# Scan stage with a quarter of the C products on GpSimd, memory stage with its steps cut up and reordered

## What was changed

In the scan stage, the product of state and C goes to GpSimd in each fourth step (`by_pool`). For these steps ScalarE copies the C bank from PSUM to SBUF (`take_c`), GpSimd multiplies two steps behind its own `w`, and TensorE adds the product three steps behind instead of one; `h` and `hc` get four buffers instead of two. The small transfers of B and C terms are issued by chunk, and the first spread waits for the three of chunk 0 only. ScalarE's first activation waits for three of GpSimd's first five instructions instead of all five. In the memory stage, W is cut into four parts that alternate with four parts of qk0, the projections v and proj and the products ga into two parts each, and the `PERIOD` is reordered; ScalarE's and VectorE's parts of the qk steps (f0 to f3) and VectorE's part of ga (gm) have places of their own. The number of matmuls stays the same.

```diff
-        h, hc, ysb = sb("states", [P, 2, CH]), sb("states_c", [P, 2, CH]), sb("yT", [P, CH])
+        h, hc, csb, ysb = sb("states", [P, 4, CH]), sb("states_c", [P, 4, CH]), sb("c_copy", [P, CH]), sb("yT", [P, CH])
...
+        c_taken, hcp_ready = sem("c_taken"), sem("hc_ready_pool")
+        by_pool = lambda s: s % 4 == 3
+        pooled = lambda n: n // 4
+        kept = lambda n: n - pooled(n)
+        weighed = lambda s: (hcp_ready, pooled(s + 1)) if by_pool(s) else (hc_ready, kept(s + 1))
+        order_of_adds = sorted(range(NS), key=lambda s: s + (3 if by_pool(s) else 1) - by_pool(s) / 2)
+        adds_until = lambda s: order_of_adds.index(s) + 1
...
+            def weigh_state(s):
+
+                pool.wait_ge(h_ready, s + 1)
+                pool.wait_ge(c_taken, pooled(s + 1))
+                if s >= 4:
+                    pool.wait_ge(added, adds_until(s - 4))
+                pool.tensor_tensor(hc[:, s % 4, :], h[:, s % 4, :], csb[:, :], ALU.mult).then_inc(hcp_ready, 1)
...
                 pool.tensor_tensor(w[:, s % SLOTS, :], inv[:, s % SLOTS, :], u[:, chunk(c)], ALU.mult).then_inc(w_ready, 1)
+                if s >= 2 and by_pool(s - 2):
+                    weigh_state(s - 2)
...
+            weigh_state(NS - 1)
...
+            def move(c, j, done):
+                sp.dma_start(bc3[32 * j:32 * j + 32, chunk(c)], terms[32 * c:32 * c + 32, j, :]).then_inc(done, 16)
+
             for j in range(3):
                 sp.wait_ge(split, j + 1)
-                for c in range(NC):
-                    sp.dma_start(bc3[32 * j:32 * j + 32, chunk(c)], terms[32 * c:32 * c + 32, j, :]).then_inc(moved, 16)
-            sp.wait_ge(moved, 16 * 3 * NC)
+                move(0, j, first_moved)
+            for c in range(1, NC):
+                for j in range(3):
+                    move(c, j, moved)
+            sp.wait_ge(moved, 16 * 3 * (NC - 1))
...
-            act.wait_ge(made, 5)
+            act.wait_ge(made, 3)
...
+            def take_c(s):
+
+                act.wait_ge(cb_done, s + 1)
+                reused(act, hcp_ready, pooled(s + 1) - 1)
+                act.activation(csb[:, :], cb[:, s % 2, :], ACT.Copy).then_inc(c_taken, 1)
...
                 factors(s)
+                if s and by_pool(s - 1):
+                    take_c(s - 1)
...
-                dve.tensor_tensor_scan(h[:, s % 2, :], ab[:, s % SLOTS, :], bb[:, s % BANKS, :], 0.0, ALU.mult, ALU.add).then_inc(h_ready, 1)
+                if s >= 4 and by_pool(s - 4):
+                    dve.wait_ge(hcp_ready, pooled(s - 3))
+                dve.tensor_tensor_scan(h[:, s % 4, :], ab[:, s % SLOTS, :], bb[:, s % BANKS, :], 0.0, ALU.mult, ALU.add).then_inc(h_ready, 1)
                 if s < NS - 1:
                     weigh(s + 1)
-                dve.wait_ge(h_ready, s + 1)
-                dve.wait_ge(cb_done, s + 1)
-                reused(dve, added, s - 1)
-                dve.tensor_tensor(hc[:, s % 2, :], h[:, s % 2, :], cb[:, s % 2, :], ALU.mult).then_inc(hc_ready, 1)
+                if not by_pool(s):
+                    dve.wait_ge(h_ready, s + 1)
+                    dve.wait_ge(cb_done, s + 1)
+                    if s >= 4:
+                        dve.wait_ge(added, adds_until(s - 4))
+                    dve.tensor_tensor(hc[:, s % 4, :], h[:, s % 4, :], cb[:, s % 2, :], ALU.mult).then_inc(hc_ready, 1)
...
             def spread_b(s):
+                if s == NSTATE:
+                    pe.wait_ge(moved, 16 * 3 * (NC - 1))
                 reused(pe, h_ready, s - BANKS + 1)
                 spread(bb[:, s % BANKS, :], s % NSTATE, s // NSTATE).then_inc(bb_done, 1)
 
             def spread_c(s):
-                reused(pe, hc_ready, s - 1)
+                if s >= 2:
+                    pe.wait_ge(c_taken, pooled(s - 1)) if by_pool(s - 2) else pe.wait_ge(*weighed(s - 2))
                 spread(cb[:, s % 2, :], s % NSTATE + NSTATE, s // NSTATE).then_inc(cb_done, 1)
 
             def add(s):
-                pe.wait_ge(hc_ready, s + 1)
-                pe.matmul(yp[:, s // NSTATE % 2, :], k.c["ident"], hc[:, s % 2, :], start=False, stop=s % NSTATE == NSTATE - 1).then_inc(added, 1)
+                pe.wait_ge(*weighed(s))
+                pe.matmul(yp[:, s // NSTATE % 2, :], k.c["ident"], hc[:, s % 4, :], start=False, stop=s % NSTATE == NSTATE - 1).then_inc(added, 1)
...
-            pe.wait_ge(moved, 16 * 3 * NC)
+            pe.wait_ge(first_moved, 16 * 3)
             spread_b(0)
             spread_b(1)
             for s in range(NS):
                 c, n = s // NSTATE, s % NSTATE
                 spread_c(s)
-                if s:
-                    add(s - 1)
+                for at in (s - 3, s - 1):
+                    if at >= 0 and by_pool(at) == (at == s - 3):
+                        add(at)
...
-        FRONT = ["qk0", "qk1", "qk2", "qk3", "v", "s1", "s2", "ga"]
+        FRONT = ["qk0a", "qk0b", "qk0c", "qk0d", "qk1", "qk2", "qk3", "f0", "f1", "f2", "f3", "va", "vb", "s1", "s2", "ga0", "ga1", "gm"]
         INVERT = ["g0", "y1", "t1", "z1", "y2", "t2", "z2", "y3", "t3", "z3", "y4", "t4", "z4"]
-        APPLY = ["W", "o", "proj"]
-
-        PERIOD = ["qk0", "W", "g0", "n", "qk1", "o", "qk2", "y1", "t1", "qk3", "z1", "proj", "y2", "t2", "v", "z2", "s1", "y3", "t3", "s2",
-                  "z3", "y4", "t4", "ga", "x", "z4"]
+        APPLY = ["W0", "W1", "W2", "W3", "W", "o", "pa", "pb"]
+
+        PERIOD = ["W0", "qk0a", "W1", "qk0b", "W2", "qk0c", "W3", "qk0d", "W", "qk1", "f0", "g0", "f1", "o", "qk2", "qk3", "y1", "t1", "f2", "pa",
+                  "z1", "f3", "pb", "y2", "t2", "va", "z2", "vb", "n", "y3", "t3", "s1", "z3", "s2", "ga0", "y4", "t4", "ga1", "gm", "z4", "x"]
...
                 pe.wait_ge(x_ready, i + 1)
                 reused(pe, bs_ready, i)
+                reused(pe, summed, i - 2)
...
+                    for a in part:
                         n = 4 * (g // 2) + a
                         mm = pe.matmul(F[:, g % 2, a * P:(a + 1) * P], w[:, n * P:(n + 1) * P], hT[:, :], start=True, stop=True)
-                    mm.then_inc(qk_done, 1)
+                    if part[-1] == 3:
+                        mm.then_inc(qk_done, 1)
...
+            def v(h):
+                def step(i, j):
+                    pe.wait_ge(rl_ready, 4 * i + 3 + h)
                     pe.matmul(F[:, h, :], hT[:, :], k.c["mv"][:, h * 512:(h + 1) * 512], start=True, stop=True)
-                pe.matmul(beta_p, hT[:, :], k.c["mbeta"], start=True, stop=True).then_inc(v_done, 1)
+                    if h:
+                        reused(pe, summed, i - 1)
+                        pe.matmul(beta_p, hT[:, :], k.c["mbeta"], start=True, stop=True).then_inc(v_done, 1)
+                return step
...
+            def ga(part):
+
+                def step(i, j):
+                    pe.wait_ge(r_ready, i + 1)
+                    for a in range(4 * part, 4 * part + 4):
+                        for q in range(NQ):
+                            for h in range(2):
+                                mm = pe.matmul(F[quad(q), h, a * 64:(a + 1) * 64], kq[half(h), a, 0, quad(q)], kq[half(h), a, :, quad(q)],
+                                               start=True, stop=True)
+                    if part:
+                        mm.then_inc(ga_done, 1)
+                return step
...
+            def apply(part):
+
+                def step(i, j):
+                    pe.wait_ge(X_ready, 5 * i + 5)
+                    for n in range(4 * part, 4 * part + 4):
+                        for q in range(NQ):
+                            mm = pe.matmul(Zp[quad(q), 32 * n:32 * n + 32], gq[quad(q), j, n, :], X[quad(q), j, n, :], start=True, stop=True)
+                    if part == 3:
+                        mm.then_inc(w_done, 1)
+                return step
...
+            def proj(part):
+                def step(i, j):
+                    pe.wait_ge(oT_ready, 2 * i + 2)
+                    for a in range(4 * part, 4 * part + 4):
+                        mm = pe.matmul(out_p, oT[:, a, :, :].rearrange("p q t -> p (q t)"), k.c["mo"][:, a * P:(a + 1) * P],
+                                       start=a == 0, stop=a == NP2 - 1)
+                    if part:
+                        mm.then_inc(p_done, 1)
+                return step
...
-            unrolled(dve, {"g0": g0, "s2": sums, "ga": ga, "W": apply, "proj": proj, **{f"qk{g}": qk(g) for g in range(4)},
+            unrolled(dve, {"g0": g0, "s2": sums, "gm": ga, "W": apply, "pb": proj, **{f"f{g}": qk(g) for g in range(4)},
```

More of the change, by code:

```diff
@@ L666, in scan_stage @@
         xn_ready, xn_turned, xnT0_ready, xnT_ready = sem("xn_ready"), sem("xn_turned"), sem("xnT0_ready"), sem("xnT_ready")
-        bc_done, split, moved = sem("bc_done"), sem("split"), sem("moved")
+        bc_done, split, first_moved, moved = sem("bc_done"), sem("split"), sem("first_moved"), sem("moved")
```

(35 more changed lines are left out.)

## The computation

```python
# scan stage: x is (32, 64, 128), 16 states per channel
def step(h, inp):
    a_t, bx_t, c_t = inp
    h = a_t * h + bx_t
    y_t = jnp.einsum('bdn,bn->bd', h, c_t)
    return (h, y_t)
...
y = jnp.moveaxis(ys, 0, 1) + D_skip * xn

# memory stage: 16 heads of 64; q, k = normalised elu + 1
def step(W, xs):
    qt, kt, vt, bt = xs
    v_old = jnp.einsum('bhij,bhj->bhi', W, kt)
    delta = bt * (vt - v_old)
    W = W + delta[..., :, None] * kt[..., None, :]
    out = jnp.einsum('bhij,bhj->bhi', W, qt)
    return (W, out)
...
attn_out = layer_out @ W_o
x = h + attn_out
```

## The kernel as it stood

| what | value |
| --- | --- |
| time, median of 3 runs | 1692.98 us |
| lowest and highest | 1682.97 and 1703.82 us |
| the profiled execution: time | 1694.13 us |
| the profiled execution: span of the trace | 1692.2 us |
| its mean granted TensorE clock | 0.889 of full speed |
| TensorE matmul (PE) busy | 1271.7 us (75%) |
| TensorE weight load (PEld) busy | 962.6 us (57%) |
| VectorE (DVE) busy | 1037.0 us (61%) |
| ScalarE (ACT) busy | 741.8 us (44%) |
| GpSimd (POOL) busy | 421.2 us (25%) |

### Its profile

One profiled execution on the slowest core, in us unless ns is written; L12 is line 12 of the kernel. 1 busy time (PEld: TensorE's weight loads), 2 busy tenths in 40 slices (PEclk: granted clock), 3 DMA queues, 4 the chain that ended last, 5 costly groups with the idle time before them and its releaser, 6 DMA issues. The chain is left out here.

```text
span 1692.2 us, 43917 instructions
## 1 busy us (share of the span) xinstructions
PE 1271.7 (75%) x18120; PEld 962.6 (57%) x18120; DVE 1037.0 (61%) x2316; ACT 741.8 (44%) x1416; POOL 421.2 (25%) x356
## 2 busy tenths in 40 slices
PE   1888847776675588778876388888888887479997
PEld 1777722223454477566665276777776776346664
DVE  1677759997786699746645345444444443456665
ACT  1565557662354477645635333434343431322221
POOL 1455425561000455424400212121111211100000
PEclk9999979897898699959979689989899996579999
DMA  5000000000000000000000100000000000000001
GB/s 206 14 17 14 1 10 1 1 0 1 1 0 1 19 17 17 2 1 2 2 1 7 44 3 4 3 3 3 3 3 3 3 3 3 1 15 19 19 19 34
DMA packets 21297, 21.98 MB, mean 13 GB/s; under 512 B 2768, under 2 KB 19840, under 8 KB 20608
## 3 DMA queue, kind: packets, MB, share of 16 engines
q1 hardware_dynamic: 21120, 19.42, 3.8%
HBM read 16.72 MB, written 2.10 MB: 11 GB/s over the span
## 5 line engine op out<-in xcount | busy, mean ns | idle before, releaser
L1842 PE MATMUL s_up<-s_xT,s_expert_weights 128*128 128x512 f32 x272 | 130.2, 602 | 3.5 <-DMA s_expert_weights<-in_experts_dram 3.5
L909 PE MATMUL b_y_bank<-b_states_c,all_pack_cst 128*128 128x512 f32 x128 | 84.7, 748 | 45.0 <-DVE b_states_c L866 44.8
L1586 DVE SCALAR_TENSOR_TENSOR m_features<-m_exp,m_relu 128x512 f32<-128x512 f32 x64 | 44.0, 688 | 119.3 <-ACT m_relu L1517 119.2
L1626 DVE TENSOR_TENSOR m_masked<-m_lower,all_pack_cst 128x1024 f32<-128x1024 f32 x64 | 78.3, 1224 | 62.7 <-PE m_lower L1448 62.7
L1536 ACT ACTIVATE m_inverse_T<-m_change 128x512 f32<-128x512 f32 x64 | 38.2, 598 | 158.0 <-PE m_change L1436 158.0
L1830 ACT ACTIVATE s_gates<-s_up,s_expert_weights 128x512 f32<-128x512 f32 x68 | 46.7, 687 | 133.5 <-PE s_up L1842 133.5
L1556 POOL TENSOR_TENSOR m_q_factors<-all_pack_cst,m_c 128x512 f32<-128x512 f32 x16 | 16.8, 1047 | 352.5 <-DVE m_c L1603 352.5
L1448 PE MATMUL m_lower<-m_inverse,m_k_products 32*128 32x64 f32 x2048 | 77.4, 289 | 32.2 <-ACT m_outT L1543 17.9
L694 POOL TENSOR_TENSOR b_inverse_u<-b_inverse,b_sqrt_delta_x 128x512 f32<-128x512 f32 x64 | 79.6, 1274 | 86.5 <-ACT b_inverse L755 86.5
L1448 PEld LDWEIGHTS m_lower<-m_inverse,m_k_products 32*128 32x128 f32 x2048 | 68.6, 199 | 42.8 <-issue 23.6
L1856 PEld LDWEIGHTS s_down<-s_down_weights,s_gated 128*128 128x128 f32 x544 | 71.3, 191 | 32.9 <-issue 31.8
(11 more groups left out here) (413 smaller groups left out, 3342.7 us busy)
## 6 DMA issues: line engine op xcount, KB each, us to landing
s_expert_weights<-in_experts_dram SPq DMA_DIRECT2D x17, 193.5 KB, 2.4
all_pack_w_e<-in_w_e_dram SPq DMA_DIRECT2D x1, 2056.0 KB, 13.1
a_context<-in_ctxT_dram SPq DMA_DIRECT2D x16, 128.0 KB, 2.2
dc_context<-in_ctxT_dram SPq DMA_DIRECT2D x16, 128.0 KB, 2.2
all_pack_w_d<-in_w_d_dram SPq DMA_DIRECT2D x1, 1408.0 KB, 9.6
all_rows<-in_rows_dram SPq DMA_DIRECT2D x1, 1088.0 KB, 8.5
all_pack_w_c<-in_w_c_dram SPq DMA_DIRECT2D x1, 1026.0 KB, 6.3
turned_rows<-all_x_tiles SPq DMA_DIRECT2D x4, 256.0 KB, 2.3
```

The lines of the kernel that those rows point to most:

```text
L909: pe.matmul(yp[:, s // NSTATE % 2, :], k.c["ident"], hc[:, s % 2, :], start=False, stop=s % NSTATE == NSTATE - 1).then_inc(added, 1)
L1626: dve.tensor_tensor(Ym[:, :, :, :], Yp[:, :, 0:256].rearrange("p q (g n) -> p q g n", n=64), k.c[f"lvl{l}"].unsqueeze(1).unsqueeze(1).to_b ...
L1842: mm = pe.matmul(up[:, c % 2, h, :], w[j]["fc1"][:, h * F1:(h + 1) * F1], xT[:, c * 512:(c + 1) * 512], start=True, stop=True)
```

## Expected

The prediction took VectorE to bound the scan stage and TensorE's program order the memory stage. About 15 us plus 27 us gave 42 us off 1693 us: 1651 us, range 1632 to 1675 us.

## On the chip

The kernel now needs 2.9% less time.

| what | before | after |
| --- | --- | --- |
| time, median | 1684.47 us (5 runs) | 1642.14 us (5 runs) |
| lowest and highest | 1681.84 and 1703.82 us | 1635.72 and 1644.61 us |
| ratio, 95% interval | | 0.971, 0.9668 to 0.9751 |
| span of the trace | 1692.2 us | 1633.9 us |
| scan stage | 194.5 us | 185.2 us |

The kernel is 2.9% faster. The ratio is taken over all executions of the two kernels and is not the quotient of the two medians, which is 0.975; the interval holds both. The traces differ by 58.3 us and the medians by 42.3 us: the trace of before is of a slower run than its median, that of after is the fastest of its five. The last three lines are read off the traces by the first instruction of each stage; "everything else" has unchanged code, so its 7.6 us are a difference between two executions and not the change.

A forecast was written before the change was run, and what follows sets the result against it.

The forecast's parts named there:

- the scan stage's term: Scan stage, bound by VectorE: products moved off, shorter start, less a slower last step, 10.8 + 2.1 + 3.5 - 1 = about 15 us.
- The waits filled: Memory stage, TensorE: reordered steps remove most waits in front of y and z, about 2.5 us per tile.
- The price: Memory stage, TensorE: W0 waits for VectorE and alternating small W and qk0 parts costs switches, together 0.8 us per tile.
- The memory stage's sum: Memory stage: net gain of 1.7 us per tile, times 16 is 27 us.
- The C products on GpSimd: Scan stage: 16 of 64 C products leave VectorE, saving 16 x 0.677 = 10.8 us; GpSimd and ScalarE should take the work.
- The start of the scan stage: First activation skips the memset wait, 2.1 us; first weighing needs three transfers, not twelve, the chain ready some 3.5 us earlier.
- The end of the stage: Scan stage: the last step ends in a slower GpSimd product, about 1 us given back.
- The rival: Memory stage: reordered ScalarE and VectorE queues and alternating shapes cancel its gain; about 1678 us, within 2% (chance 0.31).

## Review

### Why the prediction was right, and where its terms were not

The forecast was 1651 us, 42 us off: 15 us from the scan stage and 27 us from the memory stage. The median moved from 1684.47 to 1642.14 us, ratio 0.971 (0.9668 to 0.9751). That the total came out near is in part luck: the scan stage's term was too large by about 8 us and the memory stage's too small by about 12 us.

**Main cause.** TensorE bounds the memory stage, and stood idle where a step waits for a mask, an update or a copy by another engine. The new order puts independent matmuls into those waits. With the changed memory stage alone the kernel took 1645.97 us against 1691.81 us (ratio 0.9782); with the same stage but the moved steps put back where they were, it took 1683.9 us (0.9989; the ratios are taken over all executions and are not quotients of the medians). TensorE's idle time over fourteen tiles fell from 64.6 to 26.9 us, with its busy time the same (342.2 and 344.5 us). The clock does not account for it: at full clock a tile took 27.7 us before, 27.8 us with the moved steps put back, and 26.1 us with the new order.

**The waits filled: right.** The forecast was that most of the 2.8 us of waits per tile in front of y and z would go, about 2.5 us; 2.0 us went, and another 0.3 us in front of o.

**The price: right in kind, too small.** The forecast gave back 0.8 us per tile for the wait of W and for alternating W with qk0 in small parts. The idle time in front of W alone grew by 0.5 us, from 0.3 to 0.8 us. The alternation costs more than was left for it: with W in one piece, W, qk0 and qk1 together took 3.3 us instead of 4.3 where no idle time fell between them, and TensorE was busy about 0.9 us longer per tile at full clock after the change (24.6 us against 23.7).

**The memory stage's sum: too small.** The term was 27 us; the stage got 38.8 us shorter (mean 517.0 us in two traces with the stage of before, 478.2 us in three with the new one). Tiles at full clock without unexplained gaps took 27.7 us before (four of them) and 26.1 us after (five), 1.6 us less, so 25 us for sixteen: that is the forecast's mechanism, at its size. The other 14 us come from tiles that were disturbed. Before, such tiles took up to 33.9 us, and 26.7 us after is the mean of all. Two things shrank together: the time at the lower clock of 1.2 GHz (granted clock of fourteen tiles 0.95 before, 1.00 after) and idle time with no releaser in the profile (11.7 us before, 6.6 us after). The forecast counted neither. No run here changed the clock alone, but an estimate from the trace of before says that it is the larger share: one tile at a granted clock of 0.88 without unexplained gaps took 29.55 us, 1.9 us more than at 1.00, so 0.05 of clock over fourteen tiles is about 14 x 1.9 x 0.05 / 0.12 = 11 us, beside the 5 us of idle time. With the old order and useless matmuls in the waits, the clock rose to 0.97 and the kernel got slower, 1700.75 us (ratio 1.0085), so filling the waits with work that moves nothing forward is no substitute.

The Trainium skill, TensorE: Matmul & The Clock Gate, section Part 1: The HAM clock gate, says that the slow state is the default and that activity releases it. The rows agree in part: with less idle time the granted clock went from 0.95 to 1.00, and, in the changed kernel with W in one piece, one tile at 0.76 took 33.0 us where the one ahead of it at 0.98 took 27.2 us. But with the moved steps put back TensorE idled for 12% of fourteen tiles, less than the 16% of before, and the clock of that trace was 0.88, not above 0.95. So the share of idle time alone does not tell the clock here.

**The C products on GpSimd: the term that failed.** It was 16 x 0.677 = 10.8 us off VectorE. With them moved the first to last scan took 160.0 us on average, with all of them on VectorE 162.3 us: 2.3 us. First, the duration of an instruction is not what its removal saves. VectorE's cadence fell from 2.31 to 1.84 us per step, 0.47 us, because the product had stood between the weighing and the scan that reads the weighing's result; 15 such steps inside the stretch are 7.1 us. Second, GpSimd was not free at every point. Its products, and one instruction per chunk next to them, delayed `w` and made VectorE wait four more times, 2.8 us in the changed kernel's trace. The sum of these two, 4.3 us, is close to the 3.8 us of the one pair of traces.

The Trainium skill, VectorE: DVE Perf Modes, section The DRAIN you can't avoid, measured eight copies in a row with a semaphore after each and finds that it "costs nothing extra". Here an instruction that needs the result of the one right ahead of it started 0.71 us after that one, and one that does not need it 0.58 us after; the measurement decides, and the 0.13 us are part of why the saving was small. The Trainium skill, GPSIMD Engine Reference, section 4.1 Engine selection, puts a two-input elementwise instruction at about twice VectorE's time; the rows agree, 1.27 us against 0.68 us.

**The start of the scan stage: nearly right.** The forecast was 2.1 + 3.5 us. The first activation came 2.0 us and the first weighing 5.0 us earlier, and over all traces the way to the first scan was 4.6 us shorter.

**The end of the stage: right sign, too large.** One us was to be lost to a last product on the slower GpSimd. From the last scan to the next stage it took 7.5 us in each of the three traces with the change, and 7.9, 6.9, 6.9 and 6.9 us in the four with the scan stage of before: 0.3 us lost on average. The three terms, 2.3 us from the products and 4.6 us from the start less 0.3 us at the end, make up the whole: the scan stage in all gave 6.6 us on average (193.6 us in four traces, 187.0 us in three), not 15; with this stage alone changed the kernel's ratio was 0.9979 (0.9941 to 1.0017), too little for these runs to tell from nothing.

**The rival** was that the reordered queues return what the filled waits gain. It did not happen: over fourteen tiles VectorE's mask started on average 0.16 us after the last matmul of y before and 0.06 us after the change, and TensorE's wait in front of y1 for ScalarE's copy fell from 15.6 to 4.1 us. Its other half, the cost of alternating shapes, did: about 1 us per tile, less than the 2.3 us that the filled waits returned.

### What to carry to other kernels

On an engine that works in program order, find the waits of the dependent chain, measure each, and put independent work of that length behind the producer; work that moves nothing forward does not do. Price an instruction that leaves an engine by the cadence from one repeat to the next with and without it, not by its own duration, and look at what its new engine has in front of it at that point. Where TensorE changes clock between 1.2 and 2.4 GHz, compare undisturbed periods and the mean of all periods apart: the order's own gain is in the first, what the clock and the gaps add is in the difference.

### What the runs showed of the hardware that was not expected

Putting 128 matmuls of 32 x 32 in one piece instead of four pieces between larger ones made the block 1.0 us shorter where nothing interrupted it, yet the kernel took 1652.16 us instead of 1642.14 (the intervals of the two ratios overlap, so a loss is not shown, but a gain of 8 to 14 us, which was expected, is excluded). Idle time of TensorE that the profile gives no releaser for grew from 6.6 us (fourteen tiles) to 17.0 us (thirteen), 10.3 us of it in front of exactly these matmuls, and the granted clock of that profile's stretch from first to last tile was 0.90 instead of 0.97.

The transfers in the traces tell more of these gaps. The profile has a queue of the kind "instruction", here for the thirteen tiles with W in one piece (packets, MB, share):

```profile
q8 instruction: 70, 1.15, 1.3%
```

Each of its packets is 16384 bytes. The thirteen or fourteen tiles read in each of the eight traces have 111 idle stretches of TensorE without a releaser (nothing that the profile knows ended them) together, and every one ended 2.2 to 2.9 us after such a packet had started. Of TensorE's 449 other waits in the same tiles 73 ended at that distance, 16%, and of random moments 14% lie at it. So these gaps go together with the loading of instructions; no run here changed that loading, and the cause is not shown beyond this.

The same kernel without any change varied from 1678.48 to 1705.98 us over 24 runs, with a mean granted clock between 0.876 and 0.897, slower at the lower clock; the changed one stayed within 9 us in its five.
